# The order of the steps on the five engines of a decoder layer, written again

## The chip, the cores and the metric

One Trainium2 chip, all 8 cores, the same program on each. The batch of 128 sequences is split so that each core computes 16 of them on its own; no core talks to another. The metric is the device time of the slowest core in microseconds (us), as the median of several runs.

## The reference, cut to what matters

```python
def reference(x, ctx, ...):                      # x, ctx: (128, 128, 256) float32
    x = x + attn(layernorm(x), W_q, W_dkv, W_uk, W_uv, W_o, ln_gamma, ln_beta)
    x = x + xattn(layernorm(x), ctx, ctx, w1, w2, w3, w4, b1, b2, b3, b4)
    return x + ffn(layernorm(x), router, experts_gate, experts_up, experts_down, shared_gate, shared_up, shared_down)

# attn:  q = rope(x @ W_q); lat = layernorm(x @ W_dkv) * gamma + beta
#        k = rope(lat @ W_uk); v = lat @ W_uv; 16 heads of 16, causal softmax, @ W_o
# xattn: q = x @ w1.T + b1; k, v = ctx @ w2.T + b2, ctx @ w3.T + b3; 16 heads, softmax, @ w4.T + b4
# ffn:   silu(x @ shared_gate) * (x @ shared_up) @ shared_down
#        + for each of 8 experts silu(x @ gate_e) * (x @ up_e) @ down_e, weighted by the
#          router's softmax where it is among the token's top 2, else by 0
```

All eight experts are computed for every token, and the weight of an expert outside the top 2 is zero.

## The kernel before

A core's 16 sequences are 8 blocks (b0 to b7) of two sequences with 128 tokens each. A block goes through self-attention, cross-attention and the feed-forward part, and at any time several blocks are in different parts. Each product in fp16 is made of three: every float32 operand is split into a half `hi` and a remainder `lo`, ScalarE (ACT in the profile) writes `hi` out of PSUM, VectorE (DVE) or GpSimd (POOL) writes `lo`, and TensorE (PE) multiplies hi by hi, hi by lo and lo by hi (`split_product`, L1264).

The work is cut into steps, and chains list a block's steps in the order in which they depend on each other. A letter stands for a chain: W the weights' loading and splitting (15 chunks), Z the filling of paddings, I the input of self-attention (norm, queries with rotary, latent, keys, values), K the context's keys and values, X the queries of cross-attention, S and T the self-attention of the block's first and second sequence (U and V in its form for b0 and b1), C and D the cross-attention (A and B for b0), F the feed-forward part of b0 to b6, G that of b7, M a few idle turns of TensorE at the start.

Each step belongs to one engine (`DONE_BY`). The table `ORDER` has a string for each engine; a letter in it says that the next step of that chain which belongs to this engine stands here:

```python
    steps = [next(left[letter]) for letter in ORDER[engine]]
```

Every engine runs its steps strictly in this order and waits in front of a step until the semaphores of its inputs and of its buffers have been raised. The waits are written by step and block, and which user of a PSUM bank waits for which is read from TensorE's string. The fifth engine, SyncE (SP), only starts the DMAs: a wait in front of one holds up all that stand behind it.

Steps that are named below, by engine and line:

- DVE: `weight_lo` L978 (the remainder of a weight chunk), `rotary_mul` L1086, `moments` L1000 to L1008, `normalise` L1016, `latent_lo` L1117, `keys_lo` L1130, `divide` L1184 and L1187, `top` L1163 (the largest score of a row, by groups of four heads).
- ACT: `weight_hi` L828, `latent_hi` L857 and L860, `keys_hi` L895, `rotary_hi` L848, `exp` L936, `seed` L917 (writes the causal mask into a score bank ahead of the scores).
- POOL: `rotary_add` L797, `rotary_lo` L805, `rstd` L767, `split_lo` L819, `scale` L814.
- PE: `scores` and `weights` L1441, `values` L1470, `out_turn` L1478, `feature_turn` L1485, `project`, `gate`, `up`, `down` L1264.
- SP: `load_weights` L666, `pack_keys` L653 (self-attention) and L648 (cross-attention), `pack_queries` L657. The packs copy the split keys and queries within SBUF into the layout of the score products.

A chunk of weights from the fifth on waits for the remainder of an earlier chunk, as it is loaded into the same staging tile:

```python
                if n >= STAGED:
                    sp.wait_ge(chunk_lo, n - 1)
```

Keys of the next block are split into the same buffers, so `keys_hi` of b1 waits until the pack of b0 has landed:

```python
                    if packed[CROSS_OUT].begun(b - 1):
                        act.wait_ge(packed[CROSS_OUT].sem, packed[CROSS_OUT].at(b - 1))
```

Of the kernel before, what the change touches and what calls it, by code (L numbers as in the profile page):

```python
# [197 lines left out]
def blocks_of(letter):  # L198
# [41 lines left out]
    SCALAR: (  # L240
        "WWWIZKWWIIKWWIKIWIWWUVIWVKVUWIKVUUVIUVIUIXWWVIXUIVUUVVUWVIUIAVIABUBBIABTIBASTSATIIBXSAXSTKFFFTSKFFIF"
        "DFTTFTITCFFTDSDFTDSFISDSTTSCTFFSCTDCCTSCDIIFFXSTSXTCSFFTTFFSFKTFFKDICSTDSSDFSDDTFCSFICITDFCFSTFCFTDF"
        "SIICFFSXFTFSCXFSFTTFSTFKTFFFFTFICDFSFSTSDSIKDSCFDSCIDFFCTCDFCTSFFTFIITDFXFSFTCFFSTXFTFTSFFTFSFTFFFFK"
        "CDFSSISDDSTDFSDCIFDSCFTCKCFSFTICTDFTFFSTIIFFXFSFTSCXFTFTFFSFFTTKFFFFCSDFSTTSSTTCSFCTCCSFSFFFCTSFDFKX"
        "DFDFFSDXFFDTFSTCTDFTFSFFFFFDTFFCKSFSTSDSDCSFDCDSFFCDCFFCFXFFCXFDFFFFFFFFFDFFCDDFFDDFCDCCDCFCFFCFFFFF"
        "GGGFFGGFFGGFGFFFGGFFGGGGFFGGGGGGFFGGFG"),
    VECTOR: (
        "IIWWWIIWWIIIIWIWKIWIWKIVUWVUVIKWIVUIUIIKVUVIUVWIUXIXVIXUIWVUXVIUVWUIIWABVIAVBIVUAIBUIBUIXAITBISTIXSB"
        "AXIATSBAXFSFKTSTFKFFFDCDIDCDDFICCFCIFITTFITTITSITSFTTSDXXDCSFXSSXCSSDFFCDCIDCKDFCDTDKCCFIFTFIFITFITF"
        "FISTDSIFSITXTTFXDCSFXSFSCXSSFCDFICKDCFDCKDFCDCDIFTITFFIFISFTSFFIFSITXTDFXTSIDFTCTFXSIFSCDXFFSSCDFDCD"  # L250
        "CCFCCDDFKTKFFIFITFITSIFSFFSTDXITITFSTTFXDFSCDXSFCFSSXFCCDFCDKCDFCCDDFTKTFTTFTFTFSFSFFSTSTXFXXFSFSXFC"
        "DDFCSSDDCDFCDCFDDCFCCFTKTFFKFTFSFSFFSXXFDCXCFXFCDFDFCDDFCDDDFCCCFFFFDFDFFCFFCDCGFGFGGGGFFGGFFGGFGFGG"
# [1353 lines left out]
```

## Time and profile before

| | us |
|---|---|
| median of 3 runs | 475.01 |
| lowest, highest | 474.12, 475.08 |
| the profiled execution's own time | 475.62 |
| its span, slowest core (core 1) | 473.9 |
| spans of the eight cores | 467.3 to 473.9 |
| busy: PE, DVE, ACT, POOL | 415.1, 355.8, 252.7, 231.1 |

The profile is of core 1. Its times count from the span's start. Some 1.7 us of the execution's time lie outside the span. A matmul's end is modelled and matmuls overlap, so a busy PE may still have gaps: what tells is the idle time in front of a group, shown in square brackets with what ended it.

### The profile page before, as it was taken

What the parts mean: (1) busy time and instruction counts of PE and PEld (TensorE: products, weight loads), DVE (VectorE), ACT (ScalarE), POOL (GpSimd) and SP (SyncE); (2) the same over time, 40 slices, a digit from 0 to 9 for tenths busy, and PEclk for the clock granted to TensorE, in tenths of its full rate; (3) what the DMA queues carried; (4) which work ended last, traced back from release to release, by engine and by line L of the source; (5) the groups of instructions that cost most, each with busy time, mean ns of one, the idle gap of its engine ahead of it and who ended that gap; (6) DMA issues with size and microseconds to landing.
All of it is one profiled execution on the core that took longest, in us unless ns stands there. A gap on an engine that the chain in (4) does not pass through costs nothing.

```text
span 473.9 us, 12745 instructions; the slowest of 8 cores (467.3 to 473.9 us)
## 1 busy us (share of the span) xinstructions
PE 415.1 (88%) x4902; PEld 346.0 (73%) x4902; DVE 355.8 (75%) x979; ACT 252.7 (53%) x569; POOL 231.1 (49%) x308
## 2 busy tenths in 40 slices
PE   6666778877999989999999998997999998769995
PEld 6565567765878777887788777885878787657884
DVE  3678899999767889888997787687668776477443
ACT  3436456652577457746755476547563643533332
POOL 3667566230674563655366433843274324412764
PEclk9899989998999999999999999999999999998999
DMA  7666355311412120423142105310420051002201
GB/s 204 160 164 174 103 129 129 94 41 26 152 49 55 35 71 28 136 68 84 52 140 75 46 3 155 82 37 24 124 57 4 24 127 32 3 24 90 89 3 46
DMA packets 43849, 37.20 MB, mean 79 GB/s; under 512 B 5644, under 2 KB 40844, under 8 KB 42764
## 3 DMA queue, kind: packets, MB, share of 16 engines
q1 hardware_dynamic: 43788, 36.38, 28.0%
q8 instruction: 39, 0.64, 0.6%
q14 instruction: 22, 0.18, 0.1%
HBM read 21.38 MB, written 2.16 MB: 50 GB/s over the span
## 4 chain that ended last, share of the span: by engine, by line
PE 37%; DVE 33%; issue 8%; POOL 8%; ACT 7%; DMA 3%; SPq 1%; POOLq 0%; DVEq 0%; ACTq 0%
PE gate_up_bank L1264 11%; PE down_bank L1264 7%; DVE top_score L1163 5%; PE score_bank L1441 5%; PE setup_bank L1264 4%; DVE gated L1230 2%; POOL hidden_c L814 2%; POOL hidden_lo L819 2%; PE out_bank L1470 2%; DVE top_prompt L1163 2%; PE out_bank L1264 2%; DVE wide_lo L978 2%; DVE cross_qk_lo L1130 2%; DVE hidden L1240 2%; DVE lat_twice L1110 2%
## 5 line engine op out<-in xcount | busy, mean ns | idle before, releaser
L819 POOL TENSOR_TENSOR hidden_lo<-hidden_c,hidden_hi 128x256 f16<-128x256 f32 x70 | 47.0, 671 | 78.1 <-ACT hidden_hi L971 78.1
L1163 DVE TENSOR_REDUCE top_score<-score_bank 128x4 f32<-128x512 f32 x102 | 68.2, 685 | 13.9 <-PE score_bank L1441 13.4
L1264 PE MATMUL gate_up_bank<-xT_hi_ffn,wide_hi 128*128 128x256 f16 x280 | 77.6, 277 | 0.0
L1264 PE MATMUL gate_up_bank<-xT_hi_ffn,wide_lo 128*128 128x256 f16 x280 | 77.3, 276 | 0.0
L1264 PE MATMUL gate_up_bank<-xT_lo_ffn,wide_hi 128*128 128x256 f16 x280 | 77.3, 276 | 0.0
L936 ACT ACTIVATE probs<-score_bank 128x512 f32<-128x512 f32 x102 | 59.9, 599 | 19.0 <-PE score_bank L1441 18.1
L814 POOL TENSOR_TENSOR hidden_c<-hidden,coef_rows 128x256 f32<-128x256 f32 x56 | 40.8, 728 | 53.9 <-DVE hidden L1240 43.8
L971 ACT CAST hidden_hi<-hidden_c 128x256 f16<-128x256 f32 x70 | 28.4, 406 | 55.4 <-POOL hidden_c L814 52.7
L1230 DVE SCALAR_TENSOR_TENSOR gated<-tanh_sb,gate_up_bank 128x256 f32<-128x256 f32 x70 | 29.2, 417 | 31.2 <-ACT tanh_sb L957 30.4
L786 POOL TENSOR_SCALAR_AFFINE_SELECT probs<-probs 128x512 f32<-128x512 f32 x64 | 42.1, 671 | 16.3 <-ACT probs L936 16.1
L957 ACT ACTIVATE tanh_sb<-gate_up_bank 128x256 f32<-128x256 f32 x70 | 26.9, 384 | 22.9 <-PE gate_up_bank L1264 22.7
L1264 PE MATMUL down_bank<-down_hi,hidden_hi 128*128 128x256 f16 x112 | 30.8, 275 | 5.7 <-POOL hidden_lo L819 5.4
L797 POOL TENSOR_TENSOR rotary_parts<-rotary_parts 128x512 f32<-128x512 f32 x16 | 21.4, 1340 | 28.1 <-DVE rotary_parts L1086 28.1
L917 ACT CAST score_bank<-causal_bf 128x512 f32<-128x512 bf16 x48 | 28.3, 594 | 9.0 <-DVE top_score L1163 8.9
L1264 PE MATMUL down_bank<-down_hi,hidden_lo 128*128 128x256 f16 x112 | 30.5, 272 | 0.0
L1264 PE MATMUL down_bank<-down_lo,hidden_hi 128*128 128x256 f16 x112 | 30.5, 272 | 0.0
L1264 PEld LDWEIGHTS gate_up_bank<-xT_hi_ffn,wide_hi 128*128 128x128 f16 x280 | 27.7, 99 | 3.8 <-issue 1.0
L1264 PEld LDWEIGHTS gate_up_bank<-xT_hi_ffn,wide_lo 128*128 128x128 f16 x280 | 27.7, 99 | 3.7
L1264 PEld LDWEIGHTS gate_up_bank<-xT_lo_ffn,wide_hi 128*128 128x128 f16 x280 | 27.8, 99 | 2.9
L1441 PE MATMUL score_bank<-k_packed_selfo,q_packed_selfo 96*128 96x128 f16 x256 | 25.3, 222 | 2.8 <-ACT score_bank L917 1.9
L1240 DVE SCALAR_TENSOR_TENSOR hidden<-gate_up_bank,gated 128x256 f32<-128x256 f32 x56 | 23.8, 424 | 1.9
L1441 PE MATMUL score_bank<-k_packed_crosso,q_packed_crosso 96*128 96x128 f16 x248 | 23.0, 224 | 2.1 <-DVE top_score L1163 1.1
(289 smaller groups left out, 1214.4 us busy)
## 6 DMA issues: line engine op xcount, KB each, us to landing
coef_rows<-coef_scratch_ffn SPq DMA_DIRECT2D x7, 1024.0 KB, 6.7
x_in<-in_x SPq DMA_DIRECT2D x8, 256.0 KB, 4.1
ctxT_in<-in_ctxT SPq DMA_DIRECT2D x16, 128.0 KB, 2.6
x_again<-in_x SPq DMA_DIRECT2D x8, 256.0 KB, 4.6
q_packed_selfo<-self_qk_hi SPq DMA_DIRECT2D x64, 32.0 KB
k_packed_selfo<-self_qk_hi SPq DMA_DIRECT2D x32, 64.0 KB, 2.5
k_packed_crosso<-cross_qk_hi SPq DMA_DIRECT2D x32, 64.0 KB, 4.4
q_packed_crosso<-cross_qk_hi SPq DMA_DIRECT2D x32, 64.0 KB, 2.4
```

The lines of the kernel that those rows point to most:

```text
L786: nc.gpsimd.affine_select(out=weights, in_=weights, compare_op=ALU.is_ge, fill=0.0, base=0, pattern=[[0, HG], [1, SEQ]], channel_multiplie ...
L814: nc.gpsimd.tensor_tensor(f.hidden_c[:, n % 2, :], f.hidden[:, n % 2, :], f.coef_rows[:, e, :], ALU.mult).then_inc(f.hidden_scaled.sem, 1)
L819: nc.gpsimd.tensor_tensor(f.hidden_lo[:, n % 2, :], f.hidden_c[:, n % 2, :], f.hidden_hi[:, n % 2, :], ALU.subtract).then_inc(f.hidden_lo_ ...
L917: nc.scalar.copy(banks[g % len(banks)][:, :].rearrange("p (h k) -> p h k", h=HG), causal_bf[:, :].unsqueeze(1).to_broadcast([P, HG, SEQ])) ...
L936: nc.scalar.activation(probs[s][:, g * HG:(g + 1) * HG, :], bank[:, :].rearrange("p (h q) -> p h q", h=HG), ACT.Exp, scale=SCORE_SCALE).th ...
L957: nc.scalar.activation(f.tanh_sb[:, :], f.gate_up_bank[n % 2][:, 0:T], ACT.Tanh, scale=0.5 / WS).then_inc(f.tanh_done.sem, 1)
L971: nc.scalar.copy(f.hidden_hi[:, n % 2, :], f.hidden_c[:, n % 2, :]).then_inc(f.hidden_hi_done.sem, 1)
L1163: nc.vector.reduce_max((top_prompt if b in PROMPT[z] else top_score)[s][:, heads:heads + HG], bank[:, :].rearrange("p (h k) -> p h k", h=H ...
L1230: nc.vector.scalar_tensor_tensor(out=f.gated[:, :], in0=f.tanh_sb[:, :], scalar=1.0, in1=f.gate_up_bank[n % 2][:, 0:T], op0=ALU.add, op1=A ...
L1240: nc.vector.scalar_tensor_tensor(out=dst, in0=f.gate_up_bank[n % 2][:, T:2 * T], scalar=0.5 / WS, in1=f.gated[:, :], op0=ALU.mult, op1=ALU ...
L1264: last = mm(dst, a, b, start=(n == 1 and not opened), stop=(closes and n == 3 * len(pairs)), skip_group_check=True)
L1441: last = mm(bank[:, k * SEQ:(k + 1) * SEQ], q, keys, start=(k == 0 and not masks), stop=not shifts, skip_group_check=True)
```

## The change

The strings of `ORDER` are replaced by others on all five engines. Every string has the same letters in the same numbers, so every engine has the same steps; each chain keeps its own order, and only the interleaving of chains differs. TensorE's string gives each PSUM bank the same succession of users as before. The steps that stand at another place are 331 of 754 on PE (without the idle turns), 193 of 505 on DVE, 251 of 538 on ACT, 108 of 296 on POOL and 70 of 108 on SP; none moves by more than 14 places. The line of SP, before and after:

```diff
     SYNC: (
-        "IWUKWWIWWIWWKKIWWIIWKUIZWKXIISIIXTFSDIICKITKSXSDCIIFFSKTXIISDCKKFIFITISXSDKCFFKSTIKXSICFDFTKXSSDCFFK"
-        "XDCFFGFG"),
+        "WIKWWUIWWIWWKKWIIIWWZWIXIUIIKKIXTFSSDIKIKCITSXSIDICFKKFITXSSKDCIIFIFTIXSSKDCFFKTXSISICKDFFSTKXDSCFFK"
+        "XDCFFGFG"),
```

On DVE, near the start (from 21 us in the profile of before), these rows stood one after the other: the remainder of the latent (`latent_lo` of b0), the rotary product of b0's keys, the remainder of a weight chunk, the four rows of b1's moments, the next weight chunk's remainder, the remainder of b0's cross keys (`cross_qk_lo`) and the normalising of b1.

```order
17 L1117 TENSOR_TENSOR latT_split<-latT,latT_split 64x256
18 L1086 TENSOR_TENSOR rotary_parts<-setup_bank,rotary_sb 128x1024
19 L978 SCALAR_TENSOR_TENSOR wide_lo<-coef_rows,wide_hi 128x768
20 L1000 BN_STATS stats_self<-x_in 128x6 x2
21 L983 MEMSET wait_holder 128x1
22 L1005 BN_AGGR moments_self<-stats_self 128x2 x2
23 L1008 TENSOR_SCALAR variance_self<-moments_self 128x2
24 L978 SCALAR_TENSOR_TENSOR wide_lo<-x_halves,wide_hi 128x768
25 L1130 SCALAR_TENSOR_TENSOR cross_qk_lo<-down_bank,b_scaled,cross_qk_hi 128x256 x2
26 L1016 TENSOR_SCALAR x_in<-x_in,moments_self,rstd_self 128x256 x2
```

With the change the same ten places on DVE hold this.

```order
17 L978 SCALAR_TENSOR_TENSOR wide_lo<-coef_rows,wide_hi 128x768
18 L1117 TENSOR_TENSOR latT_split<-latT,latT_split 64x256
19 L978 SCALAR_TENSOR_TENSOR wide_lo<-x_halves,wide_hi 128x768
20 L1130 SCALAR_TENSOR_TENSOR cross_qk_lo<-down_bank,b_scaled,cross_qk_hi 128x256 x2
21 L1086 TENSOR_TENSOR rotary_parts<-setup_bank,rotary_sb 128x1024
22 L1000 BN_STATS stats_self<-x_in 128x6 x2
23 L983 MEMSET wait_holder 128x1
24 L1005 BN_AGGR moments_self<-stats_self 128x2 x2
25 L1008 TENSOR_SCALAR variance_self<-moments_self 128x2
26 L1016 TENSOR_SCALAR x_in<-x_in,moments_self,rstd_self 128x256 x2
```

Both weight remainders and the cross keys' remainder now stand ahead of the rotary product and of b1's moments. On ACT, beside it, `weight_hi` of the fifth chunk and `keys_hi` now stand ahead of `latent_hi`.

On PE, at 164.69 us in the profile of before, two groups of cross-attention scores of b2 (shown as one row x8) followed the end of an expert's up product; behind them came a turn of b3's self-attention output and then b3's context values (`setup_bank`).

```order
707 L1264 MATMUL gate_up_bank<-xT_hi_ffn,wide_lo 128x256
708 L1441 MATMUL score_bank<-k_packed_crosso,q_packed_crosso 128x128 x8
709 L1478 MATMUL out_bank<-ident,outT 128x128 x4
710 L1264 MATMUL setup_bank<-wide_hi,ctxT_hi 128x256
711 L1264 MATMUL setup_bank<-wide_lo,ctxT_hi 128x256
```

With the change PE has at that place one group of scores (the first sequence's), the turn, an expert's six down products, and only then the other group of scores.

```order
708 L1264 MATMUL gate_up_bank<-xT_hi_ffn,wide_lo 128x256
709 L1441 MATMUL score_bank<-k_packed_crosso,q_packed_crosso 128x128 x4
710 L1478 MATMUL out_bank<-ident,outT 128x128 x4
711 L1264 MATMUL down_bank<-down_hi,hidden_hi 128x256
712 L1264 MATMUL down_bank<-down_lo,hidden_hi 128x256
713 L1264 MATMUL down_bank<-down_hi,hidden_lo 128x256
714 L1264 MATMUL down_bank<-down_hi,hidden_hi 128x256
715 L1264 MATMUL down_bank<-down_lo,hidden_hi 128x256
716 L1264 MATMUL down_bank<-down_hi,hidden_lo 128x256
717 L1441 MATMUL score_bank<-k_packed_crosso,q_packed_crosso 128x128 x4
```

The down products, which stood behind the context values, moved to a place ahead of the second sequence's scores.

## Rows read from the trace of the kernel before

**Rows 1.** The slowest core: span and mean granted TensorE clock.

```profile
core 1: 473.9 us, clock 0.985
```

**Rows 2.** Busy time (x instructions) in three stretches: PE, PEld, DVE, ACT, POOL; PEclk, DMA, GB/s.

```profile
66.00:117.00 51.00, 41.92 (x554) 34.07 (x553) 49.43 (x129) 29.53 (x61) 18.98 (x22) 0.97 0.27 70
117.00:402.00 285.00, 267.98 (x3282) 224.60 (x3280) 222.91 (x632) 167.03 (x387) 142.14 (x194) 1.00 0.25 69
402.00:473.90 71.90, 59.69 (x582) 48.53 (x580) 37.67 (x114) 26.00 (x67) 31.12 (x46) 0.97 0.12 42
```

**Rows 3.** The chain that ended last, from 33 us: start, us, what.

```profile
33.13 0.33 SPq L666
...
36.82 4.84 DMA k_packed_crosso<-cross_qk_lo
```

**Rows 4.** DVE in order of time, 21 to 29 us: start, us, instruction, idle before.

```profile
22.20 1.22 DVE L1086 TENSOR_TENSOR rotary_parts<-setup_bank,rotary_sb 128x1024 f32<-128x1024 f32 x1 [0.70 <-PE setup_bank L1338]
23.34 0.95 DVE L978 SCALAR_TENSOR_TENSOR wide_lo<-coef_rows,wide_hi 128x768 f16<-128x768 f32 x1
...
26.22 0.86 DVE L1130 SCALAR_TENSOR_TENSOR cross_qk_lo<-down_bank,b_scaled,cross_qk_hi 128x256 f16<-128x256 f32 x2
28.01 0.73 DVE L1016 TENSOR_SCALAR x_in<-x_in,moments_self,rstd_self 128x256 f32<-128x256 f32 x2 [0.92 <-POOL rstd_self L767]
```

**Rows 5.** ACT in order of time, 20 to 23 us.

```profile
20.03 0.57 ACT L857 ACTIVATE latT<-setup_bank,constants_sb,gamma_scaled 128x256 f32<-128x256 f32 x1 [2.13 <-PE setup_bank L1352]
...
22.41 0.84 ACT L828 ACTIVATE wide_hi<-x_halves 128x768 f16<-128x768 f32 x1
```

**Rows 6.** SP's issues in order of time, 16 to 28 us.

```profile
16.16 0.34 SPq L666 DMA_DIRECT2D x_halves<-in_wide  x1
...
27.20 2.51 SPq L653 DMA_DIRECT2D k_packed_selfo<-self_qk_hi  x4
```

**Rows 7.** The DMA issued at 16.16: KB, us to landing.

```profile
x_halves<-in_wide SPq DMA_DIRECT2D x1, 384.0 KB, 5.8
```

**Rows 8.** POOL in order of time: rotary additions and what follows the first.

```profile
23.50 1.91 POOL L797 TENSOR_TENSOR rotary_parts<-rotary_parts 128x512 f32<-128x512 f32 x1 [3.41 <-DVE rotary_parts L1086]
...
27.28 0.69 POOL L767 TENSOR_TENSOR rstd_self<-variance_self,minus_half 128x2 f32<-128x2 f32 x1
```

**Rows 9.** POOL in order of time, 35 us: a later rotary addition.

```profile
35.06 1.27 POOL L797 TENSOR_TENSOR rotary_parts<-rotary_parts 128x512 f32<-128x512 f32 x1 [1.85 <-DVE rotary_parts L1086]
```

**Rows 10.** PE in order of time, 30 us: the turn of b1's input.

```profile
29.98 0.63 PE L1273 MATMUL setup_bank<-ident,x_in 128*128 128x128 f32 x4 [0.92 <-ACT values_selfo L872]
```

**Rows 11.** DVE in order of time, 53 to 67 us: its two waits there.

```profile
54.37 0.26 DVE L1184 RECIPROCAL inverse<-out_bank 128x16 f32<-128x16 f32 x1 [0.58 <-PE out_bank L1478]
...
65.80 0.69 DVE L1163 TENSOR_REDUCE top_prompt<-score_bank 128x4 bf16<-128x512 f32 x1 [0.83 <-PE score_bank L1441]
```

**Rows 12.** PE in order of time: four of its waits between 117 and 402 us.

```profile
164.69 0.62 PE L1441 MATMUL score_bank<-k_packed_crosso,q_packed_crosso 96*128 96x128 f16 x8 [0.63 <-DVE top_score L1163]
...
224.33 1.08 PE L1470 MATMUL out_bank<-probs,values_selfo 128*32 128x128 f32 x32 [0.28 <-POOL probs L786]
...
320.63 0.40 PE L1441 MATMUL score_bank<-q_packed_selfo,k_packed_selfo 98*128 98x128 f16 x4 [0.62 <-ACT probs L936]
...
323.50 0.40 PE L1441 MATMUL score_bank<-q_packed_crosso,k_packed_crosso 98*128 98x128 f16 x4 [0.69 <-ACT probs L936]
```

**Rows 13.** ACT in order of time, 323 us: the mask that PE's next scores wait for.

```profile
323.45 0.59 ACT L917 CAST score_bank<-causal_bf 128x512 f32<-128x512 bf16 x1
```

**Rows 14.** TensorE's granted clock in one stretch: PE busy, then PEclk.

```profile
425.00:428.60 3.60, 3.49 (x20) 0.61 0.28 39
```

**Rows 15.** The chain from 425 us: twelve matmuls, and later twelve of the same kind.

```profile
425.99 2.56 PE gate_up_bank L1264 x12
...
442.58 1.31 PE gate_up_bank L1264 x12
```

**Rows 16.** PE in order of time, 469 us: its last wait.

```profile
469.69 0.28 PE L1264 MATMUL setup_bank<-down_hi,self_qk_hi 128*128 128x256 f16 x1 [0.42 <-POOL self_qk_lo L819]
```

More of the change, by code:

```diff
@@ L240 @@
+        "SISIIFIFXFFIIFFFXFFFTTFTTFFFFFFSFSISSFIIKIXFIFIFFFFFFTTFFTTFFFFXFFFFSSSFSIIIFIXFFFXFFTFFKFFTTTFFFIFF"
+        "FFFSSSSFFXFXFFFKFFFTTTTFFFFFFFFFFSSSSFFXXFFFFFFFFFFFFFFFFFFFGFFFFGFFFGFGFFGGFGFFGGGGFGGGGFGFGFGG"),
     SCALAR: (
[L241 to L243 removed]
@@ L244 @@
[L244 to L252 removed]
+        "WWWIKZWWIWKIWIIWIWKWVUWVKUVIIUVUVIUWVIUKIXWWVIUXIVUVUVUWIVUAIVBIAUBBAIBTIBASTSBAIITXSAXSTKFFTFISFFKF"
@@ new lines @@
+        "DFTTFTTCFFITDSDFTDSFISDSTTSCTFFSCTCDCTIISCFFDXSTSXCTSFTFSFFTTKFFFKDICTSDSSDFSDDTSICFFTCIFFCDSTCFFTFS"
+        "IICFDFXTSFFSXFSTFCTSTFFKTFFFIFCTFFDSFSTSSDKIDSDCFCSIDFFCTCSFDCTFIFTFDTSFIFXTFFFSTXFTCFTSFFTFFSFFFTFK"
+        "DCFSSISDTSDFDSCDDSCFFCTICFFISTTDFTFKFCSIITFSFXCFSFTXFTFFTSFTFFKFTFFFCTSFSDTSSTTSCFCTCSCFSFFFSTFCDFXD"
+        "FKDFFSDXFFSDTFTCDTFTSFFFFFTDFFFCKSDFTSSSDSCFDDCFFSCDCFFCFXFFCDXFFFFFFFFFFDFFCDDFFDDFCCDCCDFFCFCFFFFF"
+        "GGGFFGGFFGGGFFFGFGFFGGFGGGFGGGGGFFGGFG"),
@@ new lines @@
+    VECTOR: (
+        "IIWWWIIWWIIWIWKIIIWIWKIUVWVUIVKWIUVUIKIIVUVIUWIVUXIXVIXUIWVUXVIUVWUIIWABVIAVBIUAVIBUIBUIXAITBISIXTBS"
+        "AXITASBAXFSFKSTFTKFFFDCDIDCDDFICCFCIFTITITFTITSITSFTTSXDXSFDXCSDSXCSSFCFDCIDCKDFTCDDKCCFIFTFIFITFTIF"
+        "FISTISDFTSXTTXFISCDFXSFSXDSSCFCIFCKDCDFCKDCICFDDFTITFFIFTISFSFIFFSITXTDFTSIXFTDTCXFSIFXSFCFDSSCDFDCD"
+        "CCFCCDDFKTKFFIFTIFITISFSFFSTDXITITFDSTXTFSCFXSDFXCFSSFCCFDKCDDCFCCTFDDTTFTFTFKTFSFSFFSSTTXFXXFSCFSXF"
+        "DCDSSFDDCCDFCFDDDCFCCFTKTFFTFFSFSFFSDXKXCFXCFDXFFCDFDDCDFDDCFCCCFFFFDFDFFCFFCDCGFGFGGGGFFGGFFGFGGFGG"
@@ L260 @@
-        "STCFFFTFSFFKCDTCDFFCFDFTCDFFCKSDFSTSFTTSCTSTFCSCFSCFFSSTFCFTFFDFFDXSCFDFFDXFSFFDTFCDTFDTSFTFFDDCFSDF"
-        "CDFFCTDFFDCFFCFFKCTSFTDSKSFSTCDSDFSCDFCSFFDCSDFCFFCFXFFCDXFFFCFFFDFFFCDDFFFDCDFFFCDFFCFFCDDFFDDFDCFC"
-        "CDDCFCFCFFDCFCFFFFFGFGGGFFFFGFGGGGFGFFFFFGGGFFFGGGGFGGFFGGGGGGFFGGGFGGGGFFG"),
+        "MMMMMMMMIMIMIKMIMMMIMMMIKMMMIMIVUKVUVUIVVUUVKVIUUVUIVUVUVIUVIUIVIXVUVXUUIVVUUVVUUIVUAIBVUVAAUVBBIAAV"
+        "IUBBAIBBAUBIBTABISBTAIASXBTSAXASKTFKFFIFTSCDFDFCDFDIDFTCFTFCTFITFCFTSDFTDFTDSFIDSTFSFITSCTSFCTSDCSTC"
@@ new lines @@
+        "FDTIFCSFXDTCFDSXCSTFFTSCTFFSFKCDTDFCFDFCTFDKCDFITCSSDISDFSTIDFCDSFTFSCIDFCTISFDCFTSDFFFTFFICSTXCFFFD"
+        "SFXTSFFFCSFTFSCTFKCTFFDFCDKCFDFFCIFTCDFFSDTISTFSFDSITCDSDFSCDSIFCFFDSCITFCFDTFICSTDFFTFFSFFXDTCFFFXT"
+        "FSTFFTFFTFSCFFFDSTDCFDFCFDCFFCFKTCDFSKFSISDSTDIDFSIDCTSFCDSFFCIDSCTFCFSTDIFTFFFTDIFSTCFXFSCFFTFXFFTF"
+        "SCTFFFSTFFDFCKCFFDTCDFFDTCFFCKTSFDSTSFTSTSCTFCSCFSCFFSSTFCFTFFDFFDXFFDCFSDXFSCFFDTFDTFDTSFTFDDSFCCDF"
+        "FFCDFTFCDFFDFCFFKCTSDFTSKSFSDTCSDFSCDFFFSCDSCDFCFFCFXCDFFXFFFCFFFDFFFDCDFFFDDCFFFDCFFCFFCDDFFDDFDCFC"
@@ L263 @@
+        "CDCDFCFFFCCDFCFFFFFGFGGGFFFFGFGGGGGFFFFFGFGGFFFGGGFGGGFFGGGGGFGFGGGFGGGFFGG"),
 }
```

9 lines of the change are left out of this document (1 added, 8 removed).

## The prediction, made before the changed kernel ran

> **What bounds the kernel now.** I read the cores first, then the busy time by stretch, then the chain that ended last, and then each engine in order of time where the chain shows waits. The slowest core needs 473.9 us at a mean granted clock of 0.985 [rows 1], so TensorE's clock takes little. The stretches tell three stages apart [rows 2]. From 66 to 117 us DVE is busy for 49.43 of 51.00 us: there VectorE is the bound, and no order can win more than the 1.6 us that are left. From 117 to 402 us it is PE, with 267.98 of 285.00 us busy; at most 17.0 us stand idle there by the profile. From 402 us on PE has 59.69 of 71.90 us, and at the very end it waits for POOL [rows 16]. Ahead of 66 us no engine is full: a chain through all engines and SP's queue sets the pace. In it the reader is to see that a weight chunk's load on SP (33.13) is followed by the pack of b0's cross keys, the last part of which takes 4.84 us from 36.82 to 41.66, and that all of DVE's later work stands behind that landing [rows 3].
>
> **The change, part by part.** Nothing is added or removed: the same instructions run, in another interleaving. So the sum is made of waits that go and waits that come. I take four places.
>
> First, the start. DVE's rotary product of b0's keys begins at 22.20 before; with the change the remainders of two weight chunks and of the cross keys are ahead of it. The second of these chunks is issued at 16.16 [rows 6] and lands 5.8 us later [rows 7], at 21.96; its hi half takes 0.84 on ACT [rows 5], its remainder 0.95 and the cross keys' 0.86 on DVE [rows 4]. 21.96 + 0.84 + 0.95 + 0.86 = 24.6 is then the earliest start of the rotary product, 2.4 us later than before. On ACT `latent_hi`, which starts at 20.03 before [rows 5], stands behind two steps more; I add 0.6 us for that and for the load of the chunk, which waits for an earlier remainder: 25.2, or 3.0 us late. What follows is POOL's addition, the hi half, the low half and `rstd` of b1, which ends at 27.97 (27.28 and 0.69) before [rows 8], 5.8 us behind the rotary product's start; b1's normalising waits for it (28.01) [rows 4].
>
> A part comes back here. The addition took 1.91 us at 23.50 [rows 8], but 1.27 us at 35.06 [rows 9]. Beside the long one DVE was computing a weight chunk's remainder, from 23.34 to 24.29 [rows 4]; with the change none runs beside it, so I price it at 1.27, 0.64 less. The Trainium skill has a rule for this (page "SBUF — State Buffer", section "SBUF: two separate sides"): a VectorE instruction with two SBUF inputs and a GpSimd instruction that reads SBUF take one shared pair of ports in turn, each for its whole length. By that rule the remainder, which reads the staging tile and the hi half, held POOL up; by the row alone, 1.91 as it stands, the sum below would be 0.6 us higher.
>
> b1's normalising is then 3.0 - 0.64 = 2.4 us later. Before, however, it ended at 28.74 [rows 4], and PE turned its result only at 29.98, as its PSUM bank was still in use [rows 10]. These 1.2 us are room, so that 2.4 - 1.2 = 1.2 us reach the chain: b1's turn, the eighth chunk's remainders and the load at 33.13 [rows 3]. SP's pack of the self-attention keys (27.20 [rows 6]) is behind the same addition and moves by about as much. Everything at 41.66 is late by 1.2 us. Bounds: 0, if the two chunks land early enough to be split in waits that ACT has anyway, and 3.0, if nothing comes back.
>
> Second, 42 to 66 us. DVE waits 0.58 us at 54.37 for the turn of b0's output, and 0.83 us at 65.80 for scores of b1 [rows 11]. The turn now stands ahead of a values product on PE, and these scores ahead of the other sequence's. DVE works in this stretch nearly without a gap, so each wait that goes is time won: 0.58 + 0.83 = 1.4 us. From 66 us DVE is full and passes on what it is given, 1.2 - 1.4 = -0.2 us. Bounds of this term: 0 and -1.4.
>
> Third, 117 to 402 us. Four of PE's waits can be followed [rows 12]. At 164.69 (0.63) the work that is put ahead is ready: a score group, a turn and an expert's down product. At 224.33 (0.28) a ready cross-attention group stands ahead as well. At 320.63 (0.62) a projection is put ahead, which was ready only after the wait, but its feeding steps on ACT, PE and DVE move forward with it. These three give 1.53 us. At 323.50 it goes the other way: scores of b7 are put ahead which need a mask that ACT writes from 323.45 for 0.59, to 324.04 [rows 13], while the weights they overtake could start at 323.50: 0.54 us lost. Net -1.0 us. The other steps of this stretch move by a place or two in both directions, and I take them as zero, between -4 (half of the waits' remaining room goes to work put ahead) and +3 (as many of the steps moved forward meet inputs that are not there).
>
> Fourth, the end. Two down products of b6 are moved ahead of one of b7. That is worth nothing: the last down product starts at 469.69, when POOL delivers [rows 16], and POOL's last rows keep their order. 0, between -0.5 and +0.5.
>
> Sum: +1.2 - 1.4 - 1.0 + 0 = -1.2 us by these places. The third stretch's unknown has more room below (4) than above (3), for which I take another -0.3: -1.5 us. Against the profiled execution's own 475.62 that makes 474.1; that execution is 0.61 above the median of the three runs, 475.01, from which I go: **473.5 us**.
>
> **The rivals.** Slower: the delay at the start is never given back. The waits at 54.37 and 65.80 are for steps that depend on b0's and b1's keys; if these are late by more than DVE, the waits stay, and from 66 us on a full DVE can give nothing back. It decides as soon as the start's delay is over 1.4 + 1.0 = 2.4 us, or over 1.0 us with the two waits kept. With them kept and the third term at +1, the time is 475.0 + 1.2 + 1.0 = 477.2 us. For it: the 3.0 us of the first place stand on a landing in a row, and SP works through its queue in order. Against it: b1's chain had a wait of its own to absorb some. Chance 0.31.
>
> No change: gains and losses of some 950 moved steps cancel, within 0.2% or 0.95 us, which is about what a measurement of this kernel tells from no change. For it: most steps move by one or two places, and at the places where the waits are long (a down product of the first routed expert, waiting for the router's coefficients) the order is nearly the old one. Against it: the named waits are on the bounding engine. 475.0 us, chance 0.20.
>
> Much faster: PE's waits in the third stretch go by far more than the three I followed, 4 us more, as neighbours on ACT and DVE move along with the steps on PE. 473.5 - 4 = 469.5 us. Against it: PE is already at 94%. Chance 0.12.
>
> One further fall of TensorE's clock, at any of the above: between 425.00 and 428.60 the granted clock is 0.61 on average, that is, partly at 1.2 instead of 2.4 GHz, and twelve matmuls take 2.56 us there against 1.31 at the full clock [rows 14, 15]. A fall more or less is 1.3 us either way; it is in the range, and in no case of its own.
>
> **How the numbers follow.** The forecast, a gain of 1 to 3.5 us (471.5 to 474.0), has 0.37. With the much faster case, faster by over 0.2% has 0.49; within 0.2% 0.20; slower 0.31. The low end adds -4 for the third term to the forecast and a fall less of the clock (-1.3): 468.2. The high end takes the start's 3.0 with nothing given back and the two waits kept: 475.0 + 3.0 = 478.0. Both signs hold most of the chance; 473.5 is the likeliest single case.
>
> **What would show it.** Right: the rotary addition of b0's keys near 26.5 us, with a length of about 1.3 us; the landing of b0's cross keys at 42.9 instead of 41.66; the two waits of DVE before 66 us gone; DVE's 66 to 117 us as full as before; PE's waits at the three places gone, and one of 0.5 us more in front of the scores of b7. Wrong: a landing of the cross keys at or before 41.7 (the first term), new DVE idle between 66 and 117 us (the second), or more idle PE between 117 and 402 us than 17.0 us (the third). The prediction falls as a whole if the small moves that I took as zero are worth more than the places that I followed.

## The result: 0.4 to 0.7% faster, from other places than the ones followed

| | before | after |
|---|---|---|
| median, four runs each | 475.04 | 471.59 |
| lowest, highest | 474.12, 475.64 | 471.05, 472.44 |
| ratio of after to before, 95% interval | | 0.9932, 0.9907 to 0.9956 |
| median of a second timing (12 runs; before 35) | 474.58 | 472.83 |
| its ratio, 95% interval | | 0.9958, 0.9933 to 0.9983 |

Both intervals lie below 1: the changed kernel is faster, by 2.1 to 4.4 us in the first timing and 0.8 to 3.2 in the second. The forecast was 473.5 with 468.2 to 478.0. Its sign and its range held. Its working held only in part, as the stages show. All medians here are of all executions, while the ratios and the means over the cores leave out the slow ones (2 of the 12 and 4 of the 35, of up to 510 and 512 us), in which the cores of one die show a lower granted clock than the others.

The slowest core of the profiled execution is now core 7; core 1, whose rows stand ahead of the prediction, has become 5.1 us shorter [rows 1]. To compare like with like, all rows below are of core 1 unless the text says otherwise. From the list of cores, span and mean granted clock:

```profile
core 1: 468.8 us, clock 0.985
...
core 7: 470.1 us, clock 0.977
```

The busy times by stretch answer to [rows 2] (PE, PEld, DVE, ACT, POOL, then PEclk, DMA share, GB/s):

```profile
66.00:117.00 51.00, 41.26 (x567) 34.18 (x566) 49.07 (x130) 30.49 (x62) 20.49 (x23) 1.00 0.31 79
117.00:402.00 285.00, 268.02 (x3298) 225.49 (x3298) 226.48 (x638) 168.52 (x391) 143.30 (x196) 1.00 0.25 70
402.00:470.00 68.00, 56.73 (x553) 45.81 (x550) 34.34 (x106) 24.77 (x64) 29.27 (x43) 0.96 0.13 44
```

PE's busy time between 117 and 402 us is the same as before, 268.02 against 267.98, and by the idle time that I named as the test (over or under 17.0 us) nothing happened. But the number of matmuls in it is 3298 instead of 3282: in the same time more was done. A stretch cut by the clock hides a gain in this way. What shows it is the time between two steps, the same ones in both kernels. I read from the traces when TensorE passed five pairs of steps that stand at the same place in both strings (named by their time in the kernel before), on all eight cores of each profile:

| between | old order | new order |
|---|---|---|
| 107 and 124 us, clock at its full level | 16.6 | 16.3 |
| 124 and 256 | 132.2 | 130.1 |
| 256 and 402 | 142.2 to 145.6, mean 143.4 | 142.5 to 145.6, mean 143.7 |
| 402 and 430 | 26.4 to 29.0, mean 27.6 | 26.2 to 28.1, mean 26.8 |
| 430 and 466 | mean 36.0 to 36.3 by profile | 36.3 to 36.4 |

The columns take together every profile in which a stretch has that order on all engines, those of the experiments too, four to nine profiles for each. 124 to 256 us is the stretch to look at: most cores lie within 0.1 us of each other there, whatever the execution, and 2.1 us are gone. 402 to 430 us gives 0.8, 430 to 466 us takes back some 0.2. The 0.3 of 256 to 402 us is hardly clear of the scatter of the single cores there, which is over 3 us with either order (the error of this difference is 0.2). Together that is 2.4 us of the 3.4.

### The profile page after: what moved, and what is told of

Its sections match the earlier page's. It is cut to its first block, busy times and chain, and to the rows that moved or that the text cites. A ratio compares the mean times of both kernels' runs of the same rounds, so it can differ in the third digit from the quotient of the medians.

```text
span 470.1 us, 12746 instructions; the slowest of 8 cores (463.6 to 470.1 us)
## 1 busy us (share of the span) xinstructions
PE 415.2 (88%) x4902; PEld 347.1 (74%) x4902; DVE 354.7 (75%) x979; ACT 252.4 (54%) x569; POOL 230.7 (49%) x308
## 4 chain that ended last, share of the span: by engine, by line
PE 39%; DVE 29%; POOL 9%; issue 8%; ACT 7%; DMA 3%; SPq 3%; POOLq 0%; DVEq 0%; ACTq 0%
PE gate_up_bank L1264 11%; PE down_bank L1264 7%; PE score_bank L1441 5%; PE setup_bank L1264 5%; DVE top_score L1163 4%; POOL hidden_c L814 3%; PE out_bank L1470 3%; DVE gated L1230 2%; POOL hidden_lo L819 2%; SPq L657 2%; ACT probs L936 2%; PE out_bank L1264 2%; DMA ctxT_in<-in_ctxT 2%; PE out_bank L1478 2%; DVE hidden L1240 1%
## 5 line engine op out<-in xcount | busy, mean ns | idle before, releaser
L971 ACT CAST hidden_hi<-hidden_c 128x256 f16<-128x256 f32 x70 | 28.3, 404 | 55.4 <-POOL hidden_c L814 52.2
L786 POOL TENSOR_SCALAR_AFFINE_SELECT probs<-probs 128x512 f32<-128x512 f32 x64 | 40.3, 644 | 13.9 <-ACT probs L936 13.7
L957 ACT ACTIVATE tanh_sb<-gate_up_bank 128x256 f32<-128x256 f32 x70 | 26.8, 382 | 21.1 <-PE gate_up_bank L1264 20.2
L917 ACT CAST score_bank<-causal_bf 128x512 f32<-128x512 bf16 x48 | 28.2, 592 | 7.9 <-DVE top_score L1163 7.6
L1264 PEld LDWEIGHTS gate_up_bank<-xT_lo_ffn,wide_hi 128*128 128x128 f16 x280 | 27.6, 99 | 2.8
L805 POOL TENSOR_TENSOR self_qk_lo<-rotary_parts,self_qk_hi 128x512 f16<-128x512 f32 x16 | 19.8, 1238 | 12.6 <-ACT self_qk_hi L848 12.6
```

The lines of the kernel that those rows point to most:

```text
L786: nc.gpsimd.affine_select(out=weights, in_=weights, compare_op=ALU.is_ge, fill=0.0, base=0, pattern=[[0, HG], [1, SEQ]], channel_multiplie ...
L917: nc.scalar.copy(banks[g % len(banks)][:, :].rearrange("p (h k) -> p h k", h=HG), causal_bf[:, :].unsqueeze(1).to_broadcast([P, HG, SEQ])) ...
L957: nc.scalar.activation(f.tanh_sb[:, :], f.gate_up_bank[n % 2][:, 0:T], ACT.Tanh, scale=0.5 / WS).then_inc(f.tanh_done.sem, 1)
L971: nc.scalar.copy(f.hidden_hi[:, n % 2, :], f.hidden_c[:, n % 2, :]).then_inc(f.hidden_hi_done.sem, 1)
L1264: last = mm(dst, a, b, start=(n == 1 and not opened), stop=(closes and n == 3 * len(pairs)), skip_group_check=True)
```

## The experiments

Each edit takes letters of `ORDER` from the one or the other kernel; each engine's string is cut where the same steps stand ahead of the cut in both. Beside the median, which is that of the slowest core, I give the change of the mean over the eight cores and all executions of a kernel against the executions of before in the same series; its error is 0.2 to 0.4 us (0.5 for the run with four executions).

**How much moves by itself.** No edit.

> The kernel before, unchanged, with a second profile: how far do the places move by themselves? Mean over the eight cores, the changed kernel was 1.1 us ahead of the kernel before at 117 us, 2.3 at 402 and 3.2 at the last down product. Theory A (the order): these leads come from the waits, so the second profile of the kernel before lies within 0.3 us of its first at each of these places. Theory B (the clock): part of the lead is that TensorE's granted clock fell at other places. Before, it fell in 112 to 120 us on 4 of 8 cores and 9 times on 8 cores in 402 to 430 us; after, on 1 core and 5 times. By B, if these falls are chance, the second profile has them in other numbers and is 0.5 us or more away at 120 or 430 us. Time 475.0 us (within 0.1%).

474.64 us, ratio 0.9991 (0.9967 to 1.0014), mean over the cores -0.2 us. Between 124 and 256 us the second profile has 132.24, the first 132.23. But the falls of the clock had moved: none in 107 to 124 us, where the first profile had four cores with one each, and 7 in 402 to 430 instead of 9. At 124 us the cores' means differ by 0.14 us, at 27 to 112 us by up to 0.46. At 117, 402 and 466 us the two profiles lie within 0.3 us of each other, as Theory A has it. The falls come in other numbers, as B has it, but they moved none of these places by B's 0.5 us.

**The changed kernel again.** No edit.

> The changed kernel again, timed in five rounds and profiled a second time. Theory A: 471.6 us, and the waits that went or came between 117 and 402 us in its first profile (up to 1.2 us each) are the same ones in the second, within 0.1 us each. Theory B: again some 1 fall of the clock over the eight cores in 112 to 120 us and 5 in 402 to 430 us if the order makes them; if they are chance, other numbers, and the time may be 1 us more.

472.83 us, ratio 0.9958, mean over the cores -2.1 us. The stretch from 124 to 256 us took 130.10, in the first profile 130.11. Of the clock, four falls in 107 to 124 us where the first had one, and 3 in 402 to 430 where it had 5. At 124 us this profile was 0.7 us behind the kernel before, where the first had been 0.75 ahead. So the lead of 1.1 us at 117 us was chance: in one profile, the time of a step ahead of 124 us is good to 1 us or so, the length of the stretch behind it to 0.1.

**The head alone, and the rest alone.**

```diff
 e1_head: new letters 1 to 147 of TENSOR (of 775), 125 of VECTOR, 99 of SCALAR, 56 of POOL, 35 of SYNC; old behind them
 e2_rest: the reverse
```

> New order up to about 117 us on all five engines, old order behind it. My prediction gave the start +1.2 and the stretch to 66 us -1.4, together -0.2. The traces say -0.35 at 107 us and -1.1 at 117 us, mean over the cores. Theory A: 0.3 us faster than before, 474.7. Theory B, if the new order keeps the clock up at 112 to 120 us: 1.1 faster, 473.9. Rival: the head gives nothing and is needed only for what follows: 475.0. The start's chain as in the changed kernel: the rotary product of the first block's keys at 25.7 instead of 22.2 us.

475.11 us, ratio 1.0001 (0.9978 to 1.0024), mean over the cores +0.5 us. The head brings nothing, the rival.

> Old order up to about 117 us, new order behind it. Theory A: the waits of PE between 117 and 402 us give 1.8 us (16.1 + 18.0 us of PE's lost time before, 13.9 + 19.1 after, of which 0.6 are three falls of the clock at 320 us that the kernel before has not), the end nothing: 473.2. Theory B: another 0.8 at 402 to 430 us from fewer falls of the clock: 472.4. Rival: the two parts are worth something only together, because the new order of the rest fits the lead of the head: 474.5 or more, with more lost PE time between 117 and 256 us than 13.9 us.

472.96 us, ratio 0.9958 (0.9929 to 0.9987), mean over the cores -2.2 us: the whole gain of the changed kernel in the same series, and the rival falls. The middle is worth the same without the new head, 130.09 us for 124 to 256. The seam costs 0.3: where the old head meets the new rest, 107 to 124 us takes 16.9 instead of 16.6.

**Only the engines that feed PE.**

```diff
 e4_mid_feed: new letters 126 to 293 of VECTOR, 100 to 291 of SCALAR, 57 to 164 of POOL, 36 to 72 of SYNC; TENSOR old
```

> Between about 117 and 256 us the new order on DVE, ACT, POOL and SP, but TensorE's old one; all else old. PE passed this stretch (between the same two steps, at 124 and 256 us) in 132.2 us before and 130.1 with the new order, alike to 0.1 us on all cores and in both profiles. Theory A1 (what I predicted by): the gain is made on PE's own string, which puts ready work ahead of a wait; then the stretch stays within 0.3 us of 132.2, or gets worse where a feeding step now comes too late for its old place. Theory A2 (the feeding engines' moves make the gain, by delivering earlier to the steps that PE waits for): 131.2 or less. Time: 475.0 by A1, 473.9 by A2.

483.4 us, ratio 1.0152 (1.0099 to 1.0205). The stretch took 140.2 us at the full clock, 8.0 more than with the old order and 10.1 more than with the new. A2 falls. A1 had left room for a stretch that gets worse, but its time of 475.0 was off by 8, and the run does not show what A1 says of the gain, that it is made on PE's own string. PE's three largest waits from 160 to 200 us on core 1, by what it waited for (us in total, times, longest):

```profile
PE score_bank L1441 <- ACT probs L936: 1.8, 2, 1.0
PE out_bank L1264 <- DVE headsT_lo L1194: 1.7, 1, 1.7
PE score_bank L1455 <- DVE top_parts L1176: 1.3, 2, 1.0
```

VectorE and ScalarE give PE things in the new sequence, PE asks for them in the old. In the kernel before these three come to 0.5, 0 and 0.4 us in the same window. Not every step needs its partner: up to 142 us the feeding engines alone bring PE 0.3 us ahead of the old order (mean over the cores), and the loss begins behind that. TensorE's new string with the old ones of the others was not tried over this stretch, as by my reading of the waits the engines would then block each other; no run shows that. What is shown is that the feeding engines' part of the gain cannot be had alone, and that all five engines together give it without the new head (two runs, above and below) and without the new order behind 256 us (the one below). I had worked out the third stretch on PE's string and named the neighbours only in passing.

**One place by itself: 163 us.**

```diff
-        "CIFTCDFCFSXTFDSXTSCFFTSCFSTFFKDCTDCFFDFDCTKCFDFICSTSDISDFSTDICFFDSFTCSIDCFTIDSFFCSFFTIDFFTFCTFCXSDCF"
+        "CIFTCDFCFSXTFDSXTSCFFTSCFSTFFKDCTDCFFDFCTFDKCDFICSTSDISDFSTDICFFDSFTCSIDCFTIDSFFCSFFTIDFFTFCTFCXSDCF"
```

> One place only: at 163 us, where PE waited 0.63 us for a maximum, the six new places of TensorE's string; all else old. My prediction said 0.63 us gained there. Theory A (as predicted): 124 to 256 us takes 131.6 instead of 132.2. Rival: what is put ahead runs out, and PE waits at the next step that needs this sequence (in the changed kernel the turn of the second sequence's sums waits 0.9 us where it waited 0.1): the stretch stays at 132.2 within 0.1. Time 474.4 or 475.0, not to be told apart by it alone.

The stretch took 132.2 on five of the eight cores, 132.28 in the mean: nothing gained, the rival. 474.85 us, ratio 0.9986 (0.9962 to 1.0009). The wait of 0.63 [rows 12] is gone, and behind it stand these in PE's rows of this kernel:

```profile
165.21 0.22 PE L1455 MATMUL score_bank<-ident_h,top_parts 128*128 128x128 f16 x1 [0.70 <-DVE top_parts L1176]
...
166.91 0.22 PE L1455 MATMUL score_bank<-ident_h,top_parts 128*128 128x128 f16 x1 [0.39 <-DVE top_parts L1176]
```

In the changed kernel it is the same, at 165.09:

```profile
165.09 0.22 PE L1455 MATMUL score_bank<-ident_h,top_parts 128*128 128x128 f16 x1 [0.75 <-DVE top_parts L1176]
```

The expert's down product that filled the first wait had been the cover of the second: it stood ahead of the turn of the maxima (the sums, in my expectation), which VectorE had not ready. Taken from there, it is missed there. By the mean over the cores PE of this run is 0.6 us ahead of the old order at 166 us and level with it again at 171 us.

**A window with its neighbours: 203 to 216 us.**

```diff
-   TENSOR  "TCFFDFCKDFCFFDFIDCTFC"
+   TENSOR  "CTFFDFCDKCFDFFCIFTCDF"
    and 14 letters of VECTOR, 8 of SCALAR, 4 of POOL
```

> Old order, with the new one in a window of some 13 us only (203 to 216 us): 14 letters of TensorE's string, 14 of DVE's, 8 of ACT's and 4 of POOL's. In the changed kernel PE passes this window 0.70 us sooner than before: a wait of 0.43 for the context keys' remainder and one of 0.34 at an expert's down product are gone and none comes in their place. Theory (a gain of neighbours that move together is local): alone it brings the same, 124 to 256 us takes 131.5 instead of 132.2 us on every core. Rival (as at 163 us, where six letters of TensorE's string alone brought nothing): the wait comes back behind the window and the stretch stays at 132.2 within 0.1. The time, 474.0 to 474.8, cannot tell 0.7 us from none.

474.86 us, ratio 1.0021 (0.9997 to 1.0044); the stretch took 132.8 instead of 132.2, so it is neither. Of its own window I had cut VectorE's part too early: it moved the remainder of a heads' output (`feature_lo`) behind four other steps, while PE's projection of it stayed where it was. PE then waited 0.62 us for it:

```profile
203.06 0.28 PE L1264 MATMUL out_bank<-wide_hi,headsT_hi 128*128 128x256 f16 x1 [0.62 <-DVE headsT_lo L1194]
```

By the mean of the cores PE was 0.75 late ahead of its window and 0.57 behind it. Inside, 0.2 came back, not 0.70. That this window is worth 0.70 by itself is not shown; the seam is confounded with it.

**The end alone.**

```diff
-        "CDFFCTDFFDCFFCFFKCTSFTDSKSFSTCDSDFSCDFCSFFDCSDFCFFCFXFFCDXFFFCFFFDFFFCDDFFFDCDFFFCDFFCFFCDDFFDDFDCFC"
-        "CDDCFCFCFFDCFCFFFFFGFGGGFFFFGFGGGGFGFFFFFGGGFFFGGGGFGGFFGGGGGGFFGGGFGGGGFFG"),
+        "CDFFCTDFFDCFFCFFKCTSFTDSKSFSTCDSDFSCDFCSFFDCSDFCFFCFXFFCDXFFFCFFFDFFFCDDFFFDCDFFFDCFFCFFCDDFFDDFDCFC"
+        "CDCDFCFFFCCDFCFFFFFGFGGGFFFFGFGGGGFGFFFFFGGGFFFGGGGFGGFFGGGGGGFFGGGFGGGGFFG"),
```

and six letters of ACT's string, three of DVE's.

> Old order, with the new one only in 402 to 430 us: 11 letters on ACT and DVE and 8 on PE. A core that keeps the clock up passes this stretch in 26.4 us with the new order and in 26.6 to 26.9 with the old; each fall adds 0.9 to 1.6. With the old order 19 of 24 cores fell there, with the new one 9 of 24. Theory B1 (the order of these few steps decides about the fall): at most 4 of 8 cores fall, the stretch takes 26.4 to 27.1 on average, 1.0 us less. Theory B2 (what came before, 117 to 402 us, decides, or chance): 6 or 7 of 8 cores fall as in the kernel before, and the stretch takes 27.6 to 28.1. Time 474.0 by B1, 475.0 by B2.

473.98 us, ratio 0.998 (0.9959 to 1.0002), mean over the cores -1.1 us. A core whose clock stays up passes in 26.3 us, where the old order needed 26.4 to 26.9. Yet six of eight cores had a fall of the clock, two of them two falls: B1 is wrong, the order of these steps does not keep the clock up. But the stretch took 27.0 us on average, as B1 had it and not B2. Over all profiles 30 of 48 cores fell there with the old order and 32 of 64 with the new. What differs is the price and the place. A fall that begins some 15 us into the stretch lies where PE waits anyway and costs 0.6 to 0.9 us, one that begins at some 23 us costs 1.6. With the old order 12 cores had one of the dear kind, with the new one 3. Two falls in a row, on 7 cores with the old order and 4 with the new, cost 2.1 and 1.4. At the full clock the stretch takes 26.7 with the old order and 26.35 with the new, so 0.3 of its 0.8 us is the order's own and the rest is the falls'.

**The parts that pay.**

```diff
 e5_combined: the old kernel, with the new letters of 117 to 256 us and 402 to 430 us
```

> Old order, with the new one only in 117 to 256 us and in 402 to 430 us. By the profiles so far the new head gains nothing, 256 to 402 us takes the same with both orders (143.3, 143.7 and 143.5 us old, 144.1, 143.5 and 143.7 new, three profiles each), and 430 to 466 us takes 0.2 longer with the new one. If the parts simply add, this is 2.1 (middle) + 1.1 (402 to 430, the clock's falls included) = 3.2 us faster in the mean over the cores than before and 0.2 to 0.5 faster than the changed kernel: some 472.0. Rival: the middle's new order needs the new order behind it: then the stretch from 256 to 402 us takes over 144.5.

471.78 us, ratio 0.9923 (0.9895 to 0.9952), mean over the cores -3.3 us: the parts add as expected, and the new head is not needed.

**Where the head's lead went.** VectorE's lead over the old order at steps that both have at the same place, mean of 24 cores with the new head against 56 with the old (error 0.2 to 0.4 us, 0.5 in the last row; minus is earlier):

| at | 36 | 42 | 66 | 80 | 90 | 117 us |
|---|---|---|---|---|---|---|
| new head | +0.4 | -0.1 | -1.5 | -1.5 | -0.2 | -0.6 |
| new, 77 us as before (16 cores) | -0.2 | -0.6 | -2.3 | -2.4 | -1.7 | -2.0 |
| new, start as before (8 cores) | +0.9 | +0.3 | -1.5 | -1.2 | +0.3 | 0.0 |

The 1.5 us at 66 us are what my first two terms were about. From 80 to 90 us, 1.25 of them are gone. PE of the changed kernel there:

```profile
76.97 0.40 PE L1441 MATMUL score_bank<-k_packed_crosso,q_packed_crosso 96*128 96x128 f16 x4 [1.72 <-DMA q_packed_crosso<-cross_qk_lo]
...
77.97 1.96 PE L1470 MATMUL out_bank<-probs,values_selfo 128*32 128x128 f32 x64
```

POOL had written the last of the masks that these two values products need at 76.59 (start and length, 74.65 + 1.94):

```profile
74.65 1.94 POOL L786 TENSOR_SCALAR_AFFINE_SELECT probs<-probs 128x512 f32<-128x512 f32 x3
```

The products stood behind cross-attention scores that wait for a pack, and VectorE, full till then, waited for their turn:

```profile
80.54 0.26 DVE L1184 RECIPROCAL inverse<-out_bank 128x16 f32<-128x16 f32 x1 [0.37 <-PE out_bank L1478]
```

The edit takes six letters of TensorE's string back:

```diff
-        "...UUVVUUIVUAIBVUVAAUVBBIAAV"
+        "...UUVVUUIVUVUAVBIAAUVBBIAAV"
```

> The changed kernel with six letters of TensorE's string as before: at 77 us the two values products of the second block stand again ahead of the first block's cross-attention scores. Over ten profiles (80 cores) VectorE is 1.5 us ahead with the new head at 66 to 80 us and only 0.2 at 90 us. Theory G (given back at one place): the scores wait there 1.7 us for the packed cross queries while the values products behind them have been ready for 1.4 us; with the six letters back the lead at 90 us is 1.2 to 1.5 us, and still 1 or more at 117 us, where it was 0.4 to 0.6: 1.0 us faster than the changed kernel, 471.3 where that has 472.3. Rival: VectorE, full from 66 us on, must do the same work anyway and another product becomes the one that is waited for: at 90 us the lead is 0.5 or less.

471.36 us, ratio 0.9934 (0.9908 to 0.9959), mean over the cores -3.0 us. The products start when their masks are there:

```profile
74.38 1.95 PE L1470 MATMUL out_bank<-probs,values_selfo 128*32 128x128 f32 x64 [0.66 <-POOL probs L786]
```

VectorE then takes 10.65 us from 80 to 90 us, where it took 11.25 with the new order and 10.0 with the old. Half of what was given back was given back here, 0.6 us; not 1.2 to 1.5, as Theory G had it. The larger lead at 117 us comes for the rest from the lead of these executions at 66 us, which no edit explains. VectorE's rows of this kernel still hold a wait of 0.35 for scores at 78.40.

**The start as before, on two engines.**

```diff
-    SCALAR: "WWWIZKWWIWKI...
+    SCALAR: "WWWIZKWWIIKW...
-    VECTOR: "IIWWWIIWWIIWIWKII...
+    VECTOR: "IIWWWIIWWIIIIWIWK...
```

> The changed kernel with the start of DVE (six letters) and of ACT (three) as before, the two chunks' parts again behind the latent's and the rotary product. My prediction gave this place +2.4 us at the normalising of the second block and +1.2 us at the landing of its predecessor's cross keys. The profiles say +1.7 at the normalising, +0.5 at the turn and nothing at the landing (-0.1). Theory as predicted: undone, the landing is 1.2 us earlier than in the changed kernel. Rival (by the profiles: the chunks' parts and the values, 0.7 to 1.6 us earlier with the change, count as much): landing within 0.3 us of that of the changed kernel. By either, POOL's rotary addition takes 1.9 us again if a remainder runs beside it, 1.3 if not.

471.98 us, ratio 0.995 (0.9927 to 0.9974), mean over the cores -2.6 us. Means over the cores, in us: b1's normalising begins at 28.3 with the old order, at 30.1 with the new, at 28.2 here. But the split of b1's cross keys, which waits for the landing of b0's, begins at 42.2, 42.0 and 42.3. Undone, the start brings nothing forward, as the rival had it. But it does not prove the rival's reason. PE, POOL and SP kept the new order, and on PE this had a price. Its next context product goes into the bank that the cross keys' remainder reads, and waited 3.05 us and more for that remainder on every core; in this wait or just behind it the granted clock fell to 0.50 on every core, and b1's turn began at 31.9 by the mean, 1.1 us later than in the changed kernel. PE's rows on core 1, where the clock was 0.50 from 26.3 to 33.1 us:

```profile
27.08 0.39 PE L1264 MATMUL down_bank<-wide_hi,ctxT_hi 128*128 128x256 f16 x1 [3.05 <-DVE cross_qk_lo L1130]
...
32.18 1.06 PE L1273 MATMUL setup_bank<-ident,x_in 128*128 128x128 f32 x4
```

What the old start would bring with PE's old string beside it is thus open. POOL's addition took 1.90 us on the two cores where 0.78 us of a remainder were left when it started, 1.36 and 1.29 where 0.24 and 0.17 were left, and 1.26 on the other four.

**All that pays.** The new order to 256 us, with the six letters at 77 us as before, the old one to 402, the new one to 430, the old one to the end.

> The parts that paid: the new order to 256 us, with the six letters at 77 us as before, the old one to 402, the new one to 430, the old one to the end. If the parts add: head -1.4, middle -2.1, 402 to 430 us -0.3 at the full clock, in the mean over the cores 3.8 to 4.5 us below the kernel before, 471.8 - 1.2 = 470.6 where the run without the new head had 471.8. Rival: the head's lead is lost again before 124 us, then as that run, 471.8.

470.13 us, ratio 0.9908 (0.9877 to 0.9938), mean over the cores -4.1 us. It is the fastest here, 4.4 us below before by the ratio. Its interval just touches that of the changed kernel's second timing and overlaps that of the first, so by the slowest core alone its lead over the changed kernel is not shown; the mean over the cores, -4.1 with an error of 0.4 against -2.1 in the second timing and -3.2 between the two first profiles, says that it is there. Against the run without the new head (-3.3) the 0.8 us are not clear of the error, so what the head adds is not shown. The stretches: 130.1, 143.0, 26.7, 36.05. The list of cores begins:

```profile
core 0: 466.3 us, clock 0.983
core 1: 462.7 us, clock 0.992
```

## Why the prediction was right in sign and partly wrong in its working

I had written that the prediction falls as a whole if the small moves that I took as zero are worth more than the places that I followed. They are, 2.1 us against 0.2. The sign and the nearness of 473.5 are thus partly luck.

**The start.** Predicted: rotary product at 25.2, rotary addition 1.3 us long, normalising 2.4 late, the landing at 41.66 late by 1.2. VectorE, POOL and, for b1's turn, PE on core 1, answering to [rows 4, 8, 10]:

```profile
25.67 1.22 DVE L1086 TENSOR_TENSOR rotary_parts<-setup_bank,rotary_sb 128x1024 f32<-128x1024 f32 x1
...
30.81 0.73 DVE L1016 TENSOR_SCALAR x_in<-x_in,moments_self,rstd_self 128x256 f32<-128x256 f32 x2 [2.55 <-POOL rstd_self L767]
```

```profile
26.97 1.27 POOL L797 TENSOR_TENSOR rotary_parts<-rotary_parts 128x512 f32<-128x512 f32 x1 [2.68 <-DVE rotary_parts L1086]
...
30.08 0.70 POOL L767 TENSOR_TENSOR rstd_self<-variance_self,minus_half 128x2 f32<-128x2 f32 x1
```

```profile
31.60 0.66 PE L1273 MATMUL setup_bank<-ident,x_in 128*128 128x128 f32 x4 [0.97 <-DVE x_in L1016]
```

The first links kept their form, each 0.6 to 0.7 us smaller than priced: by the mean of the cores +2.4 us for the product (I had 3.0), +1.7 at the normalising (2.4), +0.5 at the turn (1.2). The addition took 1.27, as priced. The step that failed is the last: "These 1.2 us are room, so that 2.4 - 1.2 = 1.2 us reach the chain". A step of this chain waits for two earlier ones. What the two chunks' parts and the values' copy gained by going first (0.7 to 1.6 us) seems to have reached the eighth chunk's remainder as early as the turn reached it late; behind the landing -0.1 us is left. This is read from the mean times of these steps; no run separates the two. I had followed only the one that got worse. On core 1 another landing now sets the time of the cross keys' split, that of a weight chunk:

```profile
34.66 6.33 DMA x_halves<-in_wide
40.99 0.02 issue
41.02 1.06 ACT wide_hi L828
```

**42 to 66 us.** Predicted: the waits of 0.58 and 0.83 [rows 11] go, -1.4. The lead grew by 1.4, from -0.1 at 42 to -1.5 at 66 us. The first wait is 0.21 on core 1 now, of the second nothing is left:

```profile
53.67 0.26 DVE L1184 RECIPROCAL inverse<-out_bank 128x16 f32<-128x16 f32 x1 [0.21 <-PE out_bank L1478]
...
65.77 0.68 DVE L1163 TENSOR_REDUCE top_prompt<-score_bank 128x4 bf16<-128x512 f32 x1
```

What failed is the sentence behind it, "From 66 us DVE is full and passes on what it is given". It is full only as long as PE keeps up, and with the products of b1 behind a pack PE no longer does. The test that I had named, idle DVE between 66 and 117 us, shows it: DVE is 0.36 us less busy than before, and the new wait at 80.54 is 0.37. Predicted for the head: -0.2. Measured: -0.6 with an error of 0.4 by the traces, +0.5 with 0.3 by the timing of the head alone. Nothing, in short: two misses of 1.2 us that cancelled.

**117 to 402 us.** Predicted -1.0 from four waits and -0.3 from the rest; measured -2.1 to 256 us and +0.3 behind it. Of the named waits, 164.69 gave nothing (shown by the edit of that place alone). That at 224.33 is below what the profile shows as a wait now, which is 0.1 us from start to start. At 320.63 the wait went. At 323.50 it went too, and the one in front of b7's scores came: the mask is written from 320.28, and PE waits 1.38 us for it, where it had waited 0.69 and then, in front of b7's scores, 0.20. That is the 0.5 us more that I had [rows 12, 13].

```profile
320.93 0.40 PE L1441 MATMUL score_bank<-k_packed_selfo,q_packed_selfo 96*128 96x128 f16 x4 [1.38 <-ACT score_bank L917]
```

```profile
320.28 0.59 ACT L917 CAST score_bank<-causal_bf 128x512 f32<-128x512 bf16 x1
```

By these rows the four places give 0.2 us together and not 1.0.

The step that failed is the last one, on the other steps: "I take them as zero". The 2.1 us come from them. From 124 us on, PE's lead over the old order (mean over the cores) is 0.9 us at 152 us, 1.1 at 160, again 0.9 at 196, 1.9 at 231 and 2.1 at 256, in both profiles of the changed kernel within 0.02 us. So half of it is made before the first place that I had named. Reading back, they are waits of 0.4 us, counted from start to start, that are gone on core 1: a turn at 131.0, a query projection at 151.1, a context product at 209.0, scores at 238.3; a turn at 227.8 went from 0.7 to 0.3. That each of them goes because of its neighbours is read from the order and not tested one by one. The rival "Much faster" had the mechanism, that neighbours on ACT and DVE move along, and priced it at 4 us.

One reading was wrong by more. I took 17.0 us as what PE can win at most. The last rows show what is missing in that. The group ahead of 320.93 starts at 319.15 and does what takes 0.23 us elsewhere; start to start it is 1.78, so 1.55 us are lost, while the bracket says 1.38. A matmul's end is modelled some 0.16 us late, and each wait is short by that. Counted from start to start, PE lost 16.1 us from 117 to 256 us and 18.0 from there to 402, more than the 17.0; in the changed kernel 13.9 and 19.1, of which 0.6 are three falls of the clock at 320 us. These totals hang on what interval between two matmuls is taken as the least (other choices give 20 to 42 us for the two stretches together); the difference of some 2 us up to 256 us does not.

**The end.** Predicted 0, between -0.5 and +0.5. From 430 us it is +0.2, at the two down products: the wait moved to the one that was put ahead.

```profile
462.68 0.28 PE L1264 MATMUL down_bank<-down_hi,hidden_hi 128*128 128x256 f16 x1 [0.86 <-POOL hidden_lo L819]
...
464.60 0.28 PE L1264 MATMUL setup_bank<-down_hi,self_qk_hi 128*128 128x256 f16 x1 [0.44 <-POOL self_qk_lo L819]
```

The last wait [rows 16] is 0.44 as before 0.42. But 402 to 430 us gave 0.8 (0.3 of it at the full clock), which I had not looked at step by step. I had only seen the fall of the clock in it and called it even.

Sum of what was measured: head 0, -2.1, +0.3, -0.8, +0.2 = -2.4 us, and the two timings say -2.0 and -3.2.

## What to carry to other kernels

Compare two orders by the time between the same two steps, never by busy or idle time in a window of the clock, and count a wait from start to start. A wait is worth its length only if the step that fills it was not the cover of the next one: follow the moved step to the place that it left. Where several engines' orders are written to fit each other, price all of them together; half of such a change can cost more than all of it brings (here +8.0 instead of -2.1 us), and a window that is cut out needs its edges at the same step on every engine.
